# Moving V products, a weight load and a gate product in a fused attention and expert kernel

### What is the reference?

```python
xn = layernorm(x)                                   # x: 4 x 8192 x 1024
# attention over every 4th token of each run of 2048: 512 tokens, 16 heads of 64, causal
q, k, v = split(xn[:, :, 0::4] @ w_in.T + b_in)
att = softmax(mask(q @ k.T / 8)) @ v @ w_out.T + b_out      # zero at the other tokens
# shared expert (width 256) and 8 routed experts (width 128), the best 6 of 8 weighted
shared = (silu(xn @ ws1) * (xn @ ws2)) @ ws3
probs = softmax(xn @ wr); w = top6(probs) / sum(top6(probs))
routed = sum_e w[e] * (silu(xn @ w1[e]) * (xn @ w2[e])) @ w3[e]
out = x + att + shared + routed
```

### What was edited?

Four edits of the order of the steps. The second half's V products, kc 0 to 3, stood in pairs 1 to 4; now kc 0 to 2 stand in pairs 2 to 4, and kc 3 also in pair 4, after its second `av`. The two steps that load the second attention's first weights move from the expert units of group 5 to those of group 4 (`ATT` is `(3, 6)`). The gate product `hg` of the last pair of units of an attention's group moves from the end of pair 7 to behind the next group's first shared unit. In the last group the experts' part of half a tile more, `dh, n - 7, 0`, stands ahead of the first down product. No engine's code for a step changes.

```diff
--- before.py
+++ after.py
@@ -77,8 +77,8 @@
         yield from tanh_unit(g, u)
     if hp == 0:
         yield ("v", seg, 0, 2)
-    elif hp <= 4:
-        yield ("v", seg, 1, hp - 1)
+    elif 2 <= hp <= 4:
+        yield ("v", seg, 1, hp - 2)
     if early:
         yield ("ln_stat", n)
     if hp >= 1:
@@ -99,6 +99,8 @@
         yield ("av", seg, hp - 1, 1)
     else:
         yield ("v", seg, 0, 3)
+    if hp == 4:
+        yield ("v", seg, 1, 3)
     yield ("pt", seg, hp, 0)
     yield ("score", seg, hp, 2)
     if early:
@@ -111,7 +113,7 @@
     if hp >= 1:
         yield ("ot", seg, hp - 1)
     yield ("pt", seg, hp, 1)
-    if not early:
+    if 4 <= hp < 7:
         yield ("hg", g, hp - 4)
 
 
@@ -133,6 +135,7 @@
 
     yield ("ua", g + 1, "s0")
     yield ("uu", g + 1, "s0")
+    yield ("hg", g, 3)
     yield ("att_off",)
     yield ("pt", seg, 7, 2)
     yield ("router", g + 1)
@@ -152,6 +155,8 @@
         yield ("dh", n - 8, 1) if last else ("uu", g, "s1")
         yield ("gate", g)
         yield ("ot", SEG_OF[g - 1], 7)
+        if last:
+            yield ("dh", n - 7, 0)
     else:
         yield ("router", g)
         yield from unit(g, "s0")
@@ -174,7 +179,7 @@
         yield from unit(g, e)
         if e == 1 and not last:
             yield from ln(n + 3)
-        if g + 1 == ATT[1]:
+        if g == ATT[0] + 1:
             if e == 2:
                 yield ("w", "att1")
             elif e == 5:
```

### Where does the old version spend its time?

One profiled execution on the slowest core, in us unless ns is written; L12 is line 12 of the kernel. 1 busy time (PEld: TensorE's weight loads), 2 busy tenths in 40 slices (PEclk: granted clock), 3 DMA queues, 4 the chain that ended last, 5 costly groups with the idle time before them and its releaser, 6 DMA issues.

```text
span 655.8 us, 11713 instructions; the slowest of 8 cores (645.0 to 655.8 us)
## 1 busy us (share of the span) xinstructions
PE 617.5 (94%) x3818; PEld 300.2 (46%) x3818; DVE 324.3 (49%) x637; ACT 179.2 (27%) x313; POOL 96.7 (15%) x170
## 2 busy tenths in 40 slices
PE   8879999999995999999999999899599999899995
PEld 3534444444442555555444444344255555444442
DVE  5564554535343565657545352626267556642322
ACT  2131211111151545455001100224245455301110
POOL 4240222212011121000121021202022000011001
PEclk9999999999996999999999999989799999999998
DMA  9999966899159777800399049966766500054004
GB/s 185 202 188 218 213 222 148 181 220 226 61 125 181 134 167 165 133 1 1 93 225 169 29 102 277 154 114 132 171 151 146 108 1 1 1 179 143 1 29 164
DMA packets 48553, 87.93 MB, mean 134 GB/s; under 512 B 23904, under 2 KB 24048, under 8 KB 47472
## 3 DMA queue, kind: packets, MB, share of 16 engines
q0 software_dynamic: 24560, 69.29, 46.3%
q1 hardware_dynamic: 23936, 17.90, 14.8%
HBM read 87.70 MB, written 16.84 MB: 159 GB/s over the span
## 4 chain that ended last, share of the span: by engine, by line
PE 74%; DMA 13%; DVE 5%; issue 3%; ACT 2%; POOL 1%; DVEq 0%; SPq 0%; POOLq 0%; ACTq 0%
PE PS L844 31%; PE PS L868 17%; PE PS L889 8%; PE PS L901 5%; PE PS L876 4%; DMA Wv<-wv 4%; DMA Wgu<-wgu 3%; PE PS L936 2%; PE PS L920 2%; DMA Wqk<-x 2%; DMA out<-res 2%; PE PS L923 2%; DMA XN<-xn_tm 1%; DMA res<-x 1%; DVE nmx L1113 1%
## 5 line engine op out<-in xcount | busy, mean ns | idle before, releaser
L844 PE MATMUL PS<-XN,Wgu 128*128 128x512 bf16 x896 | 198.9, 379 | 5.5 <-DMA Wgu<-wgu 4.1
L844 PEld LDWEIGHTS PS<-XN,Wgu 128*128 128x128 bf16 x896 | 86.5, 98 | 106.5 <-issue 6.4
L868 PE MATMUL PS<-W,HT 128*128 128x512 bf16 x448 | 105.8, 379 | 0.0
L1169 ACT ACTIVATE sil<-PS 128x512 bf16<-128x512 f32 x62 | 37.0, 597 | 218.3 <-PE PS L844 201.9
L1210 ACT ACTIVATE Pb<-PS,nmx 128x128 bf16<-128x128 f32 (+3 forms) x128 | 58.8, 526 | 82.0 <-DVE nmx L1113 82.0
L1094 DVE TENSOR_TENSOR res<-PS,res 128x512 f32<-128x512 f32 x64 | 43.7, 690 | 70.0 <-PE PS L868 31.3
L868 PEld LDWEIGHTS PS<-W,HT 128*128 128x128 bf16 x448 | 43.0, 98 | 48.5
L1113 DVE TENSOR_REDUCE nmx<-PS 128x2 f32<-128x256 f32 (+1 forms) x64 | 50.9, 816 | 23.1 <-PE PS L923 23.1
L889 PE MATMUL PS<-XN,Wqk 128*128 128x512 bf16 x256 | 60.0, 380 | 0.0
L690 POOL TENSOR_TENSOR rs<-ve,mhalf 128x1 f32<-128x1 f32 x32 | 20.5, 639 | 200.1 <-DVE ve L988 200.1
L844 PE MATMUL PS<-XN,Wsh 128*128 128x512 bf16 (+1 forms) x224 | 48.7, 372 | 0.0
(11 more groups left out here) (102 smaller groups left out, 557.4 us busy)
## 6 DMA issues: line engine op xcount, KB each, us to landing
res<-x POOLq DMA_DIRECT2D x32, 512.0 KB, 7.4
out<-res POOLq DMA_DIRECT2D x31, 512.0 KB, 4.6
XF<-x POOLq DMA_DIRECT2D x24, 512.0 KB, 10.4
Wqk<-wqk POOLq DMA_DIRECT2D x16, 512.0 KB, 6.0
G<-gates SPq DMA_DIRECT2D x7, 1024.0 KB, 10.1
Wgu<-wgu POOLq DMA_DIRECT2D x8, 512.0 KB, 18.5
Wv<-wv POOLq DMA_DIRECT2D x4, 1024.0 KB, 14.5
W<-w POOLq DMA_DIRECT2D x1, 2560.0 KB, 33.6
```

Of the source, the lines that this page charges most:

```text
L844: ins = t_.matmul(PS[:, b, t0:512], w[:, ci, c0:c0 + P], xn[:, ci, t0:512], start=(ci == 0), stop=(ci == CI - 1))
L868: ins = t_.matmul(PS[:, b, :], h_of(g, u)[:, P * t:P * (t + 1)], W3[:, k, cols], start=(k == 0), stop=(k == 9 and not attended))
L1169: s.activation(out=sil[:, i % NSIL, :], in_=PS[:, BANK[step], :], func=AF.Silu).then_inc(a_sil, 1)
```

### What were the times without the change?

| what | before |
| --- | --- |
| median of three runs | 654.76 us (654.26 to 656.0) |
| profiled execution | 657.37 us, span of its slowest core 655.8 us |
| spans of the eight cores | 645.0 to 655.8 us |
| TensorE matmul busy | 617.5 us (94%) |
| VectorE, ScalarE busy | 324.3 us (49%), 179.2 us (27%) |
| DMA engines busy, slice 361 to 377 us | under one tenth |
| DMA engines busy, slices 393 to 426 us | nine tenths |

### What did the forecast say?

The prediction took TensorE to bound the kernel, busy 617.5 of 655.8 us. Its terms, 18.6 + 3 + 0.9 = 22.5 us on the slowest core, gave 633 us, range 628 to 641.

### What happened to the run time?

New time over old: 0.9716, so faster.

The kernel after takes 636.51 us, the median of 4 runs (635.56 to 639.53), beside 655.38 us for the kernel before (654.26 to 657.5). The ratio is 0.9716, 95% interval 0.9674 to 0.9758: 18.9 us faster. In a few executions, of the kernel before as of others, the cores of one die ran at a lower granted clock and took 6 to 8% longer; they are left out of every time and ratio here.

The account below looks back on a forecast made before the run.

Parts of the forecast that it names:

- The V term, 18.6 us: Both attentions: two waits for V's second-half weights go (14.2 us), with slow products, transposes and scores behind them; 18.6 us.
- the weights would land some 4 us ahead of their first use: Attentions: moved one pair back, the first second-half V product comes some 4 us after its weights land.
- Its exponentials are ready without the filler: Pair 1 of the attentions: enough other products stand there that its exponentials are ready without the filler; no loss booked.
- The early weight loads, 3 us: Group 5: second attention's loads, issued a group earlier, leave the last transposes alone; 2.4 plus about 1.7 us, booked as 3.
- The last group, 0.9 us: Last group: the extra half tile covers TensorE's wait for the attention's output OFM; 0.9 us.
- that move: Gate product moved behind the next group's first shared unit: ends no wait that the prediction saw; 0 us.
- The way to a slower time: Same bytes in less time hold up residual tiles in the attentions and group 5's transposes: 659 us; chance of slower 0.02.

### Why was the prediction right, and where its terms were off?

**The main cause.** The kernel got faster because TensorE no longer waits for the second half of the V weights. Before, in each attention it stood 5 to 8 us for that load and then ran the products behind it at half clock (granted 0.50 on the slowest core); 10.8 to 14.3 us of waiting in all, by core (the prediction had 14.2 as the most). With the V products alone moved one pair back the kernel took 637.51 us instead of 653.76: of the whole change's 18.9 us some 16.3, or 12.4 to 17.3 by the interval. With the order of before and the load left out it took 635.60. So it is the wait, with the slow products behind it, that is worth the time, not the products' new places.

**The V term, 18.6 us, was right in kind; what it left out are waits that came in its place.** It counted 14.2 us of waiting and, behind each of the two waits, 2.2 us of slow products, transposes and scores. With the load left out the attentions (median of the cores) were 9.4 and 8.3 us shorter than before, 17.7 together. The part of that beyond the wait was 1.6 to 2.9 us in fifteen of the sixteen attentions of the eight cores, 2.3 on average, so the 2.2 was well sized. (The sixteenth also holds slow products behind another wait.) The move itself gave 8.9 and 7.7 us, 16.6 together: most of the rest went to new waits of 0.4 to 0.5 us in each attention, told of next. The forecast that the weights would land some 4 us ahead of their first use was good: 4.4 and 5.0 us on the slowest core.

**"Its exponentials are ready without the filler" was true and not enough.** The filler is the V product that left pair 1. On the slowest core the exponentials were done 0.3 us before TensorE came to their transposes. But the transposes write into the PSUM buffer of the next pair's queries, and ScalarE, which copies these out behind the exponentials, was not done: 0.41 us of waiting in the first attention and 0.48 in the second. With the V product in place there is no such wait, and the attentions are 0.5 and 0.6 us shorter (128.50 and 128.85 beside 128.98 and 129.44).

**The early weight loads, 3 us, were the step that failed.** The prediction read TensorE's 2.40 us wait for the last transposes of group 5, which came beside the weight loads, as caused by them. Moved alone, the loads gave a ratio of 0.9992 (0.9969 to 1.0016), and the slowest core still waited 0.53 us for the transposes and 1.24 us for VectorE. The delay starts earlier: GpSimd stands behind the store of a residual tile, and the normalization that feeds the transposes comes late. In the kernel before that normalization had already held up TensorE for 1.41 us, and the first weight load was issued 5.6 us after that. On seven of the eight cores the group took 52.47 us before the change and had nothing to win. Whether the loads made the 2.40 us longer than it would have been stays open: in the four profiles with the loads in group 5, five of 32 cores waited for these transposes (0.2 to 1.1 us and the 2.40), in the two with the loads a group earlier two of 16 (0.2 and 0.5).

**The last group, 0.9 us, came out at 0.70 to 0.76.** The prediction let the extra half tile cover a wait of 0.9 us for the attention's output (OFM). That wait (0.93) went, and a wait of 0.3 us for the moved gate product came in front. The prediction gave that move nothing, and it ended no wait; the gate product and the half tile without the rest made no measurable difference (ratio 1.0002, 0.998 to 1.0024).

**The way to a slower time did not come.** The prediction feared that the same bytes in less time would hold up residual tiles in the attentions and the transposes of group 5. On the slowest core the DMA share was 1.08 to 1.09 from 200.8 to 212 us, but in neither attention did TensorE wait for a transfer, and group 4, which now has the early loads, took 63.66 us as in every run.

The sum, 22.5 us, was thus 3.6 us above the measured 18.9: 3 us are the loads, the rest the new waits and what executions differ by. The range held because the V term is most of the sum. Of the 2.6 us between the V products alone and the whole change (16.3 and 18.9, against runs of before that differ by 1.6 themselves) the stages show 1.3: 0.8 in the last group and 0.5 in the first attention. The 0.5 is variation between executions, as no other edit touches the pairs where it lies: it is one more wait for ScalarE's copy of the queries, a pair or two later, which six of eight cores had (0.3 to 1.1 us) with the V products alone and three of eight (0.4 to 0.7) with the whole change.

### What carries over to other kernels?

Where a buffer's reload can only start when its last reader is done, count the time from that reader to the next user, and put at least the load's landing time (12 to 13 us for these loads) of other products between them: moving the products back by one pair, 1.7 us of matmuls in each place, won 16 us. Before a single wait is booked as a gain, look for it on all cores, and look whether the delay is there before the transfer that runs beside it: here the late normalization stood ahead of the weight loads that were blamed, and in other executions on other cores. A filler that is moved leaves a gap where it stood: look at what its place was covering, here 0.4 us of ScalarE's work ahead of a PSUM buffer.

### What did the runs show of the hardware that was not expected?

The attentions took the same time to 0.1 us on all eight cores once no load was waited for and pair 1 kept its V product (128.48 to 128.54 and 128.82 to 128.89 us), while group 5 of the same execution took 52.47 to 53.97. The 4 MB of weights, read beside the DMA transposes or a group earlier beside other work, changed no stage outside what group 5 varies by itself. And a wait of 2.40 us, much shorter than the 7.30, was already followed by the half clock: on core 2 of before

```profile
424.50:426.80 2.30, 0.00 (x0) 0.00 (x0) 1.38 (x2) 0.00 (x0) 0.00 (x0) 1.00 1.14 242
426.90:430.50 3.60, 3.60 (x39) 1.53 (x40) 0.32 (x1) 0.00 (x0) 0.00 (x0) 0.54 1.12 184
430.60:436.00 5.40, 5.40 (x27) 2.45 (x26) 0.69 (x1) 1.19 (x2) 0.00 (x0) 1.00 1.03 187
```

the granted clock is still 1.00 in the wait (first row) and 0.54 in the 3.6 us of matmuls behind it, near the lower level of 0.50.
